# Self-attention with unnormalised probabilities and outputs scaled by transposed reciprocals

**Trace summary.** The page is one execution under the profiler, slowest core; times in us unless marked ns, Lnnn a source line. Parts: engine busy times, 40 slices in busy tenths (PEclk is TensorE's granted clock), DMA queues, the critical chain, the costliest instruction groups (busy, mean ns, idle before and its releaser), DMA issues.

```text
span 2302.6 us, 44898 instructions
## 1 busy us (share of the span) xinstructions
PE 2078.0 (90%) x14664; PEld 1445.9 (63%) x14664; DVE 1337.4 (58%) x4395; ACT 1229.9 (53%) x4287; POOL 774.8 (34%) x711
## 2 busy tenths in 40 slices
PE   5885899999999999999994999996887999999898
PEld 3554677777777777777763888883554555555343
DVE  4676455666666667666563000005996666666676
ACT  4775655555555555555541211113775888888111
POOL 2333754555555555555521122223443000000000
PEclk9997999999999999999997999997998999999899
DMA  9930000000000000000003786642000000000000
GB/s 217 187 63 1 8 9 9 13 13 13 9 13 12 13 13 13 13 10 8 5 5 122 228 248 183 183 137 42 1 0 21 21 17 17 20 13 1 7 12 13
DMA packets 93915, 111.28 MB, mean 48 GB/s; under 512 B 10205, under 2 KB 86594, under 8 KB 93506
## 3 DMA queue, kind: packets, MB, share of 16 engines
q1 hardware_dynamic: 86178, 100.11, 16.2%
q0 software_dynamic: 7584, 9.21, 2.2%
HBM read 94.83 MB, written 31.12 MB: 55 GB/s over the span
## 4 chain that ended last, share of the span: by engine, by line
PE 64%; issue 19%; ACT 7%; DVE 6%; POOL 2%; DMA 1%; SPq 0%; DVEq 0%; ACTq 0%; POOLq 0%
PE bank L1756 18%; PE bank L1619 10%; PE bank L1916 6%; PE bank L1929 6%; PE bank L1782 6%; ACT arena L1408 5%; PE bank L1873 5%; PE bank L2061 5%; PE bank L1768 2%; DVE arena L837 2%; PE bank L1809 1%; PE bank L1632 1%; PE bank L2083 1%; ACT arena L1441 1%; POOL arena L709 0%
## 5 line engine op out<-in xcount | busy, mean ns | idle before, releaser
L1619 PE MATMUL bank<-ident,arena 112*122 112x112 f32 (+6 forms) x2884 | 382.9, 269 | 129.6 <-ACT arena L1434 28.0
L1619 PEld LDWEIGHTS bank<-ident,arena 112*122 112x122 f32 (+6 forms) x2884 | 314.8, 141 | 236.7 <-issue 109.2
L1467 ACT ACTIVATE arena<-arena 112x488 f32<-112x488 f32 x256 | 180.4, 705 | 370.1 <-DVE arena L1110 370.0
L709 POOL TENSOR_TENSOR arena<-arena,power 122x8 f32<-122x8 f32 (+1 forms) x160 | 263.0, 1644 | 109.9 <-DVE arena L1135 108.2
L1756 PE MATMUL bank<-c_rounded 128*122 128x512 f32 x768 | 291.2, 409 | 7.4 <-DVE X L1156 7.3
L1561 ACT ACTIVATE arena<-bank,arena 125x112 f32<-125x112 f32 x768 | 262.8, 373 | 61.2 <-DVE arena L1268 58.3
L1110 DVE CUSTOM_DVE_ANT_0 arena<-bank,arena 112x488 f32<-112x488 f32 x256 | 169.9, 664 | 160.1 <-PE bank L1782 150.6
L1142 DVE COPY arena<-bank 122x448 f32<-122x448 f32 x256 | 159.9, 625 | 149.3 <-PE bank L1619 147.3
L1408 ACT ACTIVATE arena<-arena 112x112 f32<-112x112 f32 x512 | 192.6, 381 | 61.2 <-DVE arena L837 61.2
L656 POOL TENSOR_TENSOR arena<-arena 112x448 f32<-112x448 f32 x128 | 120.6, 943 | 230.8 <-DVE arena L845 230.7
L1194 DVE TENSOR_SCALAR arena<-bank,arena 128x256 f32<-128x256 f32 x42 | 18.4, 481 | 299.2 <-PE bank L1929 299.2
(11 more groups left out here) (218 smaller groups left out, 4039.0 us busy)
## 6 DMA issues: line engine op xcount, KB each, us to landing
arena<-in_L_ffn_w SPq DMA_DIRECT2D x42, 1024.0 KB, 5.5
sorted_rows<-const_blank_rows SPq DMA_DIRECT2D x1, 16254.0 KB, 98.0
arena<-in_ctx SPq DMA_DIRECT2D x32, 375.0 KB
arena<-sorted_rows SPq DMA_DIRECT2D x21, 258.0 KB, 4.4
weights<-in_L_xattn_Wkv SPq DMA_DIRECT2D x1, 2048.0 KB, 13.2
weights<-in_L_ffn_We SPq DMA_DIRECT2D x2, 1024.0 KB
X<-in_x SPq DMA_DIRECT2D x1, 1792.0 KB, 10.1
token_sums<-X SPq DMA_DIRECT2D x1, 1792.0 KB, 10.4
```

The costliest lines, as they stand in the source:

```text
L709: gp.tensor_tensor(c0_unit_rs[i][0:rows, :], c0_ms[i][0:rows, :], power[0:rows, 0:8], ALU.pow)\
L1467: act.activation(c0_P[h % 2], c0_P[h % 2], ACT.Exp, bias=c0_neg[s][:, h:h + 1], scale=-1.0, accum_out=c0_sum[s][:, h:h + 1]).then_inc(sems ...
L1619: return pe.transpose(dst, src, ident[0:rows, 0:rows])
```

**Starting point.**

| what | value |
|---|---|
| time, median of 3 runs | 2305.75 us (2304.75 to 2306.51) |
| the profiled execution's own time | 2304.46 us |
| span of the profiled execution | 2302.6 us |
| granted TensorE clock, mean | 0.97 |
| busy in the span | PE 2078.0 us (90%), DVE 1337.4 (58%), ACT 1229.9 (53%), POOL 774.8 (34%) |
| a stretch of layer 0's self-attention, 115 to 173 us | PE 48.60, DVE 41.75, ACT 44.03, POOL 21.65 us busy, clock 1.00 |
| a stretch of layer 1's self-attention, 1612 to 1670 us | PE 47.30, DVE 53.70, ACT 43.72, POOL 23.84 us busy, clock 1.00 |

**Computes.**

```python
qkv = (x @ w_qkv).reshape(B, L, 3, H, Dh)            # H = 16 heads, Dh = 16
attn = jnp.einsum('bhid,bhjd->bhij', q, k) * scale
attn = attn + phi_bias(L)[None, None]
attn = jax.nn.softmax(attn, axis=-1)
out = jnp.einsum('bhij,bhjd->bhid', attn, v)
return out @ w_proj + b_proj                         # added to x
```

**Change tried.** The probabilities are transposed as the exponential leaves them. One reciprocal of all 16 row sums is transposed by TensorE, copied by ScalarE, and spread over the 16 rows of each head by two small products with a constant of ones and zeros; ScalarE copies the unscaled outputs, and VectorE multiplies both. VectorE's order within a cycle changes, and one constant (`rank256`, used by layer 1's feed-forward) is loaded with layer 1's weights.

```diff
@@ constants
+        "spread_heads": (np.arange(2 * 128)[None, :] // DH == np.arange(H)[:, None]).astype(f),
@@ signals
-        signal("at_inv_ready", GR, in_order=True)
-        signal("at_P_ready", GR, in_order=True)
+        signal("at_inv_ready", 1, in_order=True)
+        signal("at_o_kept", 2, in_order=True)
-        signal("at_o_psum", 1, credit=True, in_order=True)
+        signal("at_o_psum", 3, credit=True, in_order=True)
@@ GpSimd, cycle
-                    for g in (3, 0, 1, 2):
...
-                        gp.wait_ge(*ready("at_inv_ready", s, i + first, g + 1))
-                        gp.tensor_tensor(at_P[s][:, g:H:GR, :], at_P[s][:, g:H:GR, :],
-                                         at_inv[s][:, g:H:GR].unsqueeze(2).broadcast_to([L, H // GR, L]), ALU.mult)\
-                            .then_inc(sems["at_P_ready"][s], 1)
...
+                    if later:
                         deviation(later)
@@ VectorE
-                def inverse(now, g):
-                    s, n = now[0], now[1] + first
-                    v.wait_ge(*ready("at_exp_ready", s, n, g + 1))
-                    v.reciprocal(at_inv[s][:, g:H:GR], at_sum[s][:, g:H:GR]).then_inc(sems["at_inv_ready"][s], 1)
+                def inverse(done):
+                    s, n = done[0], done[1] + first
+                    v.wait_ge(*ready("at_exp_ready", s, n))
+                    v.reciprocal(at_inv[s], at_sum[s]).then_inc(sems["at_inv_ready"][s], 1)
+
+                def output(done):
+
+                    s, n = done[0], done[1] + first
+                    v.wait_ge(*ready("at_o_kept", s, n))
+                    v.wait_ge(*ready("at_o_psum", s, n))
+                    v.tensor_tensor(at_oT[s].rearrange("p c k -> p (c k)"), at_oT_raw.rearrange("p c k -> p (c k)"),
+                                    bank[4][:, 0:KC * L], ALU.mult).then_inc(sems["at_oT_ready"][s], 1)
@@ VectorE, cycle
+                    if now:
+                        shift(now, 0)
+                        shift(now, 1)
                     if done:
-                        inverse(done, 3)
+                        inverse(done)
                     if later:
...
                         stats(later)
-                    if now:
-                        shift(now, 0)
-                        shift(now, 1)
                     if done:
                         transposed(done, 0)
...
                     if now:
-                        inverse(now, 0)
                         shift(now, 2)
                     if coming:
                         queries_keys(coming, 2)
                         queries_keys(coming, 3)
+                    if coming:
+                        values(coming)
+                    if done:
+                        output(done)
                     if now:
                         shift(now, 3)
-                        inverse(now, 1)
-                    if coming:
-                        values(coming)
                     if later:
                         normalize(later)
-                    if now:
-                        inverse(now, 2)
                     if done:
                         residual(done)
@@ ScalarE, cycle
                         exponent(now, 2)
                     if done:
                         s, n = done[0], done[1] + first
-                        act.wait_ge(*ready("at_o_psum", s, n))
-                        act.copy(at_oT[s].rearrange("p c k -> p (c k)"), bank[6][:, 0:KC * L])\
-                            .then_inc(sems["at_oT_ready"][s], 1)
+                        act.wait_ge(*ready("at_o_psum", s, n, 1))
+                        act.copy(at_invT, bank[4][0:H, D:D + L]).then_inc(sems["at_o_kept"][s], 1)
+                        act.wait_ge(*ready("at_o_psum", s, n, 2))
+                        act.copy(at_oT_raw.rearrange("p c k -> p (c k)"), bank[6][:, 0:KC * L])\
+                            .then_inc(sems["at_o_kept"][s], 1)
@@ TensorE
                 def transposed(now, g):
                     s, n = now[0], now[1] + first
-                    pe.wait_ge(*ready("at_P_ready", s, n, g + 1))
+                    pe.wait_ge(*ready("at_exp_ready", s, n, g + 1))
@@ TensorE, cycle
+                        pe.wait_ge(*ready("at_inv_ready", s, n))
+                        transpose(bank[4][0:H, D:D + L], at_inv[s], L).then_inc(sems["at_o_psum"][s], 1)
                         for o in range(KC):
...
                         ins.then_inc(sems["at_o_psum"][s], 1)
+                        pe.wait_ge(*ready("at_o_kept", s, n, 1))
+                        for o in range(KC):
+                            ins = pe.matmul(bank[4][:, o * L:(o + 1) * L], spread_heads[:, o * 128:(o + 1) * 128],
+                                            at_invT, start=True, stop=True)
+                        ins.then_inc(sems["at_o_psum"][s], 1)
                     if coming:

                         s, n = coming[0], coming[1] + first
                         pe.wait_ge(*ready("at_qk_ready", s, n))
-                        if done:
-
-                            pe.wait_ge(*ready("at_oT_ready", done[0], done[1] + first))
                         for j, dst in enumerate((bank[7], bank[6])):
+                            if done and j:
+
+                                pe.wait_ge(*ready("at_oT_ready", done[0], done[1] + first))
                             for c in range(4):
```

More of the change, by code:

```diff
@@ L40 @@
 HUGE = 3e38
-CONSTS, A0_LOADS, C0_LOADS, L1_LOADS = 10, 3, 14, 22
+CONSTS, A0_LOADS, C0_LOADS, L1_LOADS = 10, 3, 14, 23
 MAX_TILES = B * L // TILE
@@ L133, in decoder @@
         rel_table = sb("rel_table", [BUCKETS, H])
-        rank9, rank256, rank_mod = sb("rank9", [L, E0 + 1]), sb("rank256", [L, D]), sb("rank_mod", [L, E1])
+        rank9, rank_mod = sb("rank9", [L, E0 + 1]), sb("rank_mod", [L, E1])
         power = sb("power", [128, 16])
+        spread_heads = sb("spread_heads", [H, KC * 128])
         WEIGHTS, ARENA = 12300, 34200
@@ L188, in decoder @@
         f1_we, f1_be = w1(128, KC, E1 * D), w1(E1, D)
+        rank256 = w1(L, D)
         t = carver(arena, ARENA)
@@ L204, in decoder @@
         at_oT, at_y = [t(128, KC, L) for _ in two], [t(L, D) for _ in two]
-        t(128, 2 * KC * L)
+        at_oT_raw = t(128, KC, L)
+        at_invT = t(H, L)
+        t(128, KC * L - L)
         ATTENTION = 16785
@@ L502, in _ @@
                       (bucket_onehot[:], const["bucket_onehot"]), (rel_table[:], a["L1_attn_rel_bias_table"]),
-                      (r0_consts, const["route"]), (rank9[:], const["rank9"]), (rank256[:], const["rank256"]), (rank_mod[:], const["rank_mod"])]
+                      (r0_consts, const["route"]), (rank9[:], const["rank9"]), (rank_mod[:], const["rank_mod"]),
+                      (spread_heads[:], const["spread_heads"])]
             assert len(consts) == CONSTS
@@ L554, in _ @@
                   (f1_wg, a["L1_ffn_Wg"].rearrange(chunked, p=128)), (f1_bg, bcast(a["L1_ffn_bg"], L)),
-                  (f1_be, a["L1_ffn_be"]), (c1_own, const["head_rows"]),
+                  (f1_be, a["L1_ffn_be"]), (rank256, const["rank256"]), (c1_own, const["head_rows"]),
                   (c1_o, a["L1_xattn_Wo"].rearrange(chunked, p=128)),
@@ L649, in cycle @@
                 def cycle(now, done, coming, later):
-                    for g in (3, 0, 1, 2):
-                        if not (done if g == 3 else now):
-                            continue
-                        s, i = done if g == 3 else now
-                        gp.wait_ge(*ready("at_inv_ready", s, i + first, g + 1))
-                        gp.tensor_tensor(at_P[s][:, g:H:GR, :], at_P[s][:, g:H:GR, :],
-                                         at_inv[s][:, g:H:GR].unsqueeze(2).broadcast_to([L, H // GR, L]), ALU.mult)\
-                            .then_inc(sems["at_P_ready"][s], 1)
-                        if g == 0 and later:
-                            deviation(later)
-                    if later and not now:
+                    if later:
                         deviation(later)
@@ L1327, in route @@
                     if part == 3:
-                        v.scalar_tensor_tensor(f1_pick[s], f1_logits[s], f1_top[s], rank256[:], ALU.is_ge, ALU.mult)\
+                        v.scalar_tensor_tensor(f1_pick[s], f1_logits[s], f1_top[s], rank256, ALU.is_ge, ALU.mult)\
                             .then_inc(route, 1)
```

**Predicted.** Bound taken: a loop of TensorE's scores, VectorE's shifts, ScalarE's exponentials and the transposes of queries and keys. About +1.0 us per layer 0 cycle and +1.2 us in layer 1 made +33 us, less about 3: 2335 us, range 2312 to 2355.

**After the run.** Slower: a run takes 1.9% more time than it did.

| | before | after |
|---|---|---|
| time, median of 4 runs | 2306.13 us (2304.75 to 2307.48) | 2348.89 us (2346.23 to 2351.94) |
| ratio to before | | 1.0186 (95%: 1.0174 to 1.0198) |
| busy POOL in the span | 774.8 us | 648.4 us |
| first to last start of a shift, layer 0 | 166.0 us | 181.5 us |
| first to last start of a shift, layer 1 | 175.3 us | 209.4 us |

The account below looks back on a forecast made before the run.

Parts of the forecast that it names:

- GpSimd's multiplications and the four reciprocals are beside the loop: In layer 0's self-attention cycle, GpSimd's multiplications and the four reciprocals, which the change removes, were taken not to bound it.
- The first shift starts 0.85 us sooner: With shifts ahead of reciprocal and statistics, VectorE's first shift starts about 0.2 us after the scores: 0.85 us less per cycle.
- The third of the four groups of exponentials is about 0.95 us later against the first: Reciprocal and statistics (1.1 us) now precede the third shifts, so ScalarE's exponential of that group starts about 0.95 us later.
- The chain behind them costs 0.9 to 1.0 us: Reciprocals' copy (0.25 us), spreading products (0.3), values (0.4) and scaling (0.4) precede half the transposes; with overlap, 0.9 to 1.0 us.
- About +1.0 us for each cycle of layer 0: The sum of gains and losses for each of some 15 full cycles in layer 0's self-attention: about +1.0 us.
- About +1.2 us for each cycle of layer 1: In layer 1 the rotation (0.75 us) also precedes the third group, while normalisation falls from 0.95 us: about +1.2 us.
- Fill, drain and the smaller constant give back 3 us: Fill, drain and a smaller constant load were to give back about 3 us of the +33 us.
- The way to a faster kernel, 2285 us, if only the earlier first shift counted: Third group and scaling hide in waits; only the earlier first shift counts, 30 times 0.7 us: about 2285 us; faster 0.14.

**Why the prediction was right in its direction, and where it was short.**

The main cause: normalising the outputs through transposed and spread reciprocals puts a serial chain (copy of the reciprocals, spreading products, values, scaling) into the loop that sets the cycle, and in layer 1 TensorE moreover runs a part of each steady cycle at its lower clock. The kernel went from 2306.13 to 2348.89 us. With VectorE's first two groups of shifts moved ahead and GpSimd still multiplying, it took 2303.66 us, no difference from before (ratio 0.9994, 0.9984 to 1.0003); with the new normalisation in VectorE's old order it took 2341.9 us, about 36 of the 42.8 us. From its first to its last shift (VectorE's step between the scores and the exponentials) layer 0 takes 15.5 us more and layer 1 34.1 us; the prediction's sum had about 15 and 18.

- **GpSimd's multiplications and the four reciprocals are beside the loop: right for GpSimd.** GpSimd was busy 126 us less (774.8 to 648.4), and the time rose; the chain of work traced back through layer 0 of the kernel before (110 to 140 us) has no piece of GpSimd. Of the reciprocals the fourth was not beside the loop: it stood ahead of the first shift, as the prediction's own next step has it.
- **The first shift starts 0.85 us sooner: right.** From the scores' end to the first shift it took 1.06 us, and 0.22 us after: 0.84 us less.
- **The third of the four groups of exponentials is about 0.95 us later against the first: right in kind, too large.** It was 0.64 us (3.83 to 4.47 us). The third shifts started 4.48 us behind the first, where 4.75 was reckoned. The reason given, the statistics ahead of the third shifts, explains only a part: with the statistics moved behind these shifts the distance was still 4.33 us, because ScalarE, now started sooner, waited for TensorE's transposes, which the order had not moved.
- **The chain behind them costs 0.9 to 1.0 us: right in sum.** From the third exponentials to the end of the next scores it went from 5.02 to 6.00 us, and it was 6.00 us with the new normalisation in the old order too. The terms were less good: the spreading products took 0.69 us, where 0.3 was estimated, and the sum did not say what overlaps. In the trace the copy of the unscaled outputs (0.33 us) and four of the eight transposes (0.60 us) run within the chain; that the sum came out is in part luck. A piece of the chain was no need of the method: the values waited for the spreading products, though only the outputs' products read the buffer that they fill. With that wait shortened by one step the kernel took 2336.59 us, 12.3 us less; layer 0's cycle fell by 0.32 us, and in layer 1 two cycles also returned to the full clock.
- **About +1.0 us for each cycle of layer 0: slightly high.** It was +0.81 us (10.89 to 11.70).
- **About +1.2 us for each cycle of layer 1: this step failed.** It was +2.37 us (11.31 to 13.68). What the prediction left out is the clock. Every product in its sum was priced as in the kernel before, where layer 1's cycles ran at a granted clock of 1.00. After, the clock stood at 0.88 over a cycle, with a stretch at 0.50 in which the projection took 1.92 us for 1.03; from the last four transposes to the end of the next scores it took 4.12 us, against 2.71 us in layer 0. At full clock the step was near: with seven spare products in TensorE's waits of layer 1, the six steady cycles whose clock stayed at 1.00 took 12.38 us on average, +1.07 us, and in the changed kernel itself the one cycle at 1.00, the last ahead of the steady ones, took 12.68 us. But the 1.2 us was stated and not added up from terms, so this does not confirm a mechanism. The other 1.3 us are the clock's, and they are on the loop: with the layer-norm statistics moved behind the third shifts, two neighbouring cycles of the same instructions took 12.00 us at 1.00 and 13.41 us at 0.87, and the stretch from the projection to the end of the scores, which releases the next shift, 2.27 and 3.70 us. Over the 11 steady cycles of the changed kernel this is about 14 us of the 42.8 us, an estimate from the periods of 13.68 and 12.38 us. That the time still came out within the stated range is not the sum's merit, as no term of it stood for the clock.
- **Fill, drain and the smaller constant give back 3 us: near.** The stretches outside the two self-attentions' shifts became 5.4 us shorter; no run separates the constant from the rest.
- **The way to a faster kernel, 2285 us, if only the earlier first shift counted: it did not happen.** Even with GpSimd's normalisation kept, shifting first took 0.14 us off layer 0's cycle and added 0.12 us to layer 1's, with no gain in the time that can be measured.

The Trainium skill, in "TensorE: Matmul & The Clock Gate", section "What's actually happening", says that the throttled state is the default and that activity releases it. The trace agrees: in layer 1 the granted clock fell to 0.50 behind a cycle's waits of 0.88 and 1.08 us and returned to 1.00 behind products without a pause.

The Trainium skill, in "SBUF — State Buffer", section "SBUF: two separate sides", says that VectorE and GpSimd share one pair of ports as an exclusive lock, and that the loser waits for the whole instruction. The trace agrees that one holds the other up: in layer 1 the normalisation took 0.95 us beside a GpSimd multiplication of 0.94 us and 0.41 us without it; whether VectorE stood still for the whole of it, the rows do not show. That gain was in the prediction.

What stays open is what tips the clock. Layer 0's cycles of 11.70 us kept it at 1.00, and so did layer 1's of before, though TensorE waited 1.22 us at one place of theirs; with seven spare products it stayed up in some cycles and fell in others of the same program.

**What to carry to other kernels.**

Taking 126 us of work off an engine that was beside the loop bought nothing here, and a replacement that needs several engines in turn costs whatever of it does not overlap, wherever its result releases the loop's next step. When a signal's count grows, look again at every old wait for the whole count: here shortening one such wait took 12 us off. And when a change lengthens a cycle in which TensorE waits, price its products at the lower clock too: here a cycle of layer 1 lost more to the clock (1.3 us) than to everything else (1.1 us).

**What the runs showed of the hardware that was not expected.**

- The granted clock can fall and return within every cycle of a loop: over a whole cycle of 13.68 us it reads 0.88, and the windows inside read 0.50 and 1.00. Neighbouring cycles of the same instructions can differ in it (12.00 us at 1.00, 13.41 us at 0.87).
- The two small products that spread the reciprocals took 0.69 us together, more than twice the 0.3 us estimated for them.
- The products of 128x64 that were meant to fill TensorE's waits took 0.25 us each (eight took 2.00 us), and with fourteen of them a steady cycle of layer 1 took 13.58 us at a clock of 1.00, against 13.68 us at 0.88 without any; the kernel was slower (2358.33 us).
